# Query bias by accumulating DMAs on the staged rows, and four key and value tiles staged beside the ranking, in a relational graph attention kernel

## The chip, the cores and the metric

The kernel runs on one core of a Trainium2 chip. The metric is the device time of one execution in microseconds, the median of three runs for the kernel before.

## The reference

A layer of relation-aware graph attention with residual and layer norm. There are N = 6250 nodes with 256 features, E = 100000 edges, each with a source, a destination and one of R = 5 relations, and H = 4 heads of 64:

```
Q, K, V = x @ W[r] + b[r]            for each relation r: (R, N, 256) each, weights 256 x 256
score[e] = sum(Q[rel, dst] * K[rel, src]) / 8          per head
alpha[e] = softmax of score over the edges with the same (dst, rel)
out[n]   = sum over edges with dst n of alpha[e] * V[rel, src]
result   = layernorm(x + out + bias)
```

All is float32.

## The kernel before

Five engines have a program each, written as straight-line code, and meet through semaphores. All orders below are written out by hand; only the places of TensorE's turnings come from a small planner.

**Products.** Nodes are cut into NT = 49 tiles of 128 (the last has 106). TensorE (loop at L625) works through NO = 392 chunks, numbered o. The first NOQ = 147 are queries: three chunks a tile (two of 512 columns, one of 256, for the five relations' 1280 columns). The other 245 are keys and values: five chunks of 512 a tile, one for each relation. A chunk is two float32 products over the 256 features (L642), each recorded as two instructions. At a query tile's first chunk TensorE also turns the next tile of x (`turn_x`, L569), which ScalarE copies to SBUF. Chunks go round four PSUM banks, so chunk o waits for the eviction of chunk o - 4.

**Query bias.** Each of the first OA = 138 chunks begins with a product of three rows of ones with the bias, split into three bf16 rows (L639). GpSimd makes this split at the start (L429 to L434), SP moves the three rows into place (L505). ScalarE then evicts the chunk with a copy (`evict`, L787). The chunks from OA on have no bias product: VectorE evicts them and adds a bias spread over the partitions (L1182 for queries, L1188 for keys and values).

**Staging.** Query rows of a tile are collected in `stage_q` (two slots) and SP stores them to `q_tab` with one DMA of 640 KB (L523); key and value rows are collected in `stage` (two slots) and ScalarE's queue stores them to `kv_tab`, 1280 KB a tile (L805). The query weights come first in ScalarE's queue (L776), then the ten key and value weights (L778, L779), then ScalarE begins its first copy.

**Sort and ranking.** Meanwhile VectorE sorts the edges by destination and relation with a bitonic network of 320 min/max steps (L1007), plus seven pairs of sign steps and a last pair of copies (L1018). Fifteen times TensorE turns the keys (`turn_keys`, L579). The planner (L119 to L142) places each turning behind the chunk at which TensorE, with 3.7, 3.5 and 1.9 steps of the sort per chunk, should be when the sort gets there; here the fifteen lie at chunks 32 to 103. Then VectorE ranks (`ranks`, L1108), during which TensorE gives it one prefix sum (`prefix`, chunk OP = 133), makes first indices and begins to evict at chunk 138.

**Query rows by segment.** The ranking gives a list of (node, relation) segments. GpSimd stores the ranks and tables (L439 to L444), gathers the list (L447), waits until all query rows are stored, and gathers 288 times 128 query rows into a ring of 13 slots (L459). SP stores each to `q_seg` (L515). Gather j also waits until a share of the key and value chunks is evicted: `done_chunks` (L379) asks for (j - 72) * 245 / 288 of them (EASE = 72). Beside the chunks from Z = 144 on VectorE makes the index arrays in steps (`indices`, L1021), TensorE casts and shifts rows (chunks Z + 5 and Z + 8), and in `turn_same` (L614), once for each of the 26 chunks from Z + 13 on, it turns flags that ScalarE has repeated (L812, L814) and ScalarE copies the result (L830) before it repeats the next.

**Edge loop.** When all stores have landed, VectorE signals `s_ready` (L1203), and the loop over the edges begins: gathers of key/value rows (L477), scores, softmax, sums, and at the end the layer norm.

Of the kernel before, what the change touches and what calls it, by code (L numbers as in the profile page):

```python
# [5 lines left out]
P = 128  # L6


def gnn_kernel(nc, x, src, dst, etype, Wq, bq, Wk, bk, Wv, bv, bias, out):
# [4 lines left out]
    N, C = x.shape  # L14
# [107 lines left out]
    OS = None  # L122
    for o in range(NO):
        pe_at += (3.7, 3.5, 1.9)[o % QC] if o < NOQ else 2.6
# [15 lines left out]
    assert OP not in turn_at and OP > max(turn_at)  # L140

    Z = NOQ - 3  # L142
    assert OS < OA < NOQ and Z + 15 + NCK + 4 < NO, Z

    ctx = ExitStack()
    with ctx:
# [40 lines left out]
        b3 = cut(R * C // 2)[0:3].bitcast(bf16)  # L187
# [7 lines left out]
        bq_sb = stage[:, 1, 0:R * C]  # L195
# [13 lines left out]
        bias_in, bias_r = cut(C)[0:R], cut(C)[0:R]  # L209
        bias_hi, bias_mid, bias_lo = (cut(C // 2)[0:R].bitcast(bf16) for _ in range(3))  # L210
        ones3 = cut(P // 2)[0:3].bitcast(bf16)
# [82 lines left out]
        s_bin, s_split, s_b3 = sem("s_bias_in"), sem("s_bias_split"), sem("s_bias_rows")  # L294
# [9 lines left out]
        s_qout = [sem("s_qout0"), sem("s_qout1")]  # L304
# [78 lines left out]

        def wait_pq_out(eng):
            for i in range(PQ):
                eng.wait_ge(s_pqout[i], 16 * len(range(i, NQ, PQ)))
# [17 lines left out]
        def _(pool):  # L404
# [7 lines left out]
            diagonal(ident, 0, -1)  # L412
# [13 lines left out]
            c(nc.gpsimd.memset(ones3[:], 1.0))  # L426
            nc.gpsimd.memset(eps_t[:], EPS).then_inc(s_const, 1)

            pool.wait_ge(s_bin, 16)  # L429
            c(nc.gpsimd.tensor_copy(bias_hi[:], bias_in[:]))  # L430
            c(nc.gpsimd.tensor_tensor(bias_r[:], bias_in[:], bias_hi[:], ALU.subtract))
            c(nc.gpsimd.tensor_copy(bias_mid[:], bias_r[:]))
            c(nc.gpsimd.tensor_tensor(bias_r[:], bias_r[:], bias_mid[:], ALU.subtract))
            nc.gpsimd.tensor_copy(bias_lo[:], bias_r[:]).then_inc(s_split, 1)  # L434

# [16 lines left out]
            pool.wait_ge(s_qout[0], 16 * (NT // 2 + 2))  # L452
            pool.wait_ge(s_qout[1], 16 * (NT // 2))
# [36 lines left out]
        def _(sp):  # L490
# [12 lines left out]
            sp.wait_ge(s_split, 1)  # L503
            for j, part in enumerate((bias_hi, bias_mid, bias_lo)):
                sp.dma_start(b3[j:j + 1, :].rearrange("o (u c) -> o u c", c=C), part[:]).then_inc(s_b3, 16)  # L505
            for u, b in ((0, bv), (1, bk)):
# [59 lines left out]
        def _(pe):  # L566
# [58 lines left out]
            for o in range(NO):  # L625
# [24 lines left out]
                if o == OP:  # L650
                    prefix()
# [818 lines left out]
```

## Time and profile before

| | us |
|---|---|
| median of 3 runs | 2312.66 (2307.2 to 2314.29) |
| profiled execution | 2310.86 |
| its span | 2309.1 |
| PE / PE weight loads / DVE busy | 1719.6 / 1142.2 / 1630.5 |
| ACT / POOL busy | 1033.3 / 1138.7 |
| granted TensorE clock, mean share | 0.929 |
| DMA moved | 555.34 MB, 241 GB/s |

PE is TensorE, DVE is VectorE, ACT is ScalarE, POOL is GpSimd; SPq, ACTq and POOLq are the DMAs that the engines issue. An engine's busy time is the sum over its instructions. A row of the timeline has the start, the duration, the engine, the line, the operation, output and inputs with their shapes, and in brackets how long the engine stood idle before and what released it ("issue" and "remote" where the profile shows no releaser). All times are microseconds from the start of the span. Most SBUF arrays are cuts of one tensor called `region`, so rows are told apart by their lines.

### The profile page before, as it was taken

The numbers are of one execution on the slowest core, as the hardware profiler recorded it, in microseconds if no ns is written. First come the engines' busy times: TensorE is split into PE (matmuls) and PEld (weight loads), VectorE is DVE, ScalarE is ACT, GpSimd is POOL, SyncE is SP. The second block draws the span as 40 slices with busy tenths as digits, with TensorE's granted clock in tenths as the row PEclk, the third lists the DMA queues.
The fourth block names the chain that finished last, engine by engine and source line by source line (L and its number), as shares of the span: only waits on it lengthen the run. The fifth ranks groups of instructions, "written<-read, shape, count | busy, mean of one in ns | idle before, by whom it ended". The sixth has DMA issues, their size and how long they took to land.

```text
span 2309.1 us, 33166 instructions
## 1 busy us (share of the span) xinstructions
PE 1719.6 (74%) x7565; PEld 1142.2 (49%) x7565; DVE 1630.5 (71%) x4177; ACT 1033.3 (45%) x4003; POOL 1138.7 (49%) x1215
## 2 busy tenths in 40 slices
PE   6999994299999993577676667666767666767645
PEld 2444441034444442366565556555656555556534
DVE  8888982034333433688888878888878888878857
ACT  2322310020000000166776767776777777767644
POOL 1000037646666205666666666666666666666205
PEclk9999996699999996798999999999999999999878
DMA  6333337769999637988888888888888888888306
GB/s 202 124 120 113 138 134 245 215 220 320 331 327 336 228 149 252 291 280 276 275 276 283 277 282 278 273 285 272 275 285 274 278 283 275 269 284 275 117 1 205
DMA packets 339496, 555.34 MB, mean 241 GB/s; under 512 B 44045, under 2 KB 238831, under 8 KB 339298
## 3 DMA queue, kind: packets, MB, share of 16 engines
q0 software_dynamic: 80880, 256.60, 34.9%
q1 hardware_dynamic: 222180, 228.67, 30.9%
q10 hardware_dynamic: 36238, 67.94, 8.2%
q8 instruction: 61, 1.00, 0.2%
q14 instruction: 137, 1.12, 0.2%
HBM read 412.09 MB, written 140.94 MB: 240 GB/s over the span
## 4 chain that ended last, share of the span: by engine, by line
PE 32%; issue 20%; DVE 19%; POOL 13%; another core or an unknown queue 6%; ACT 5%; DMA 2%; SPq 1%; DVEq 1%; ACTq 0%; POOLq 0%
PE sums L642 20%; POOL region L477 13%; PE sums L706 6%; DVE region L1007 5%; PE pairs L718 3%; ACT region L891 3%; DVE region L1279 2%; DVE region L1221 2%; ACT acc L909 1%; DVE region L1210 1%; SPq L541 1%; DMA region<-in_x 1%; DVE acc L1306 1%; DVEq L1297 1%
## 5 line engine op out<-in xcount | busy, mean ns | idle before, releaser
L477 POOL DMA_INDIRECT region<-kv_tab,kvidx x831 | 804.6, 968 | 582.2 <-issue 200.4
L642 PE MATMUL sums<-region,acc 128*128 128x512 f32 (+2 forms) x1568 | 691.0, 586 | 5.0 <-DVE region L1182 3.3
L891 ACT ACTIVATE region<-region 128x64 f32<-128x64 f32 x2392 | 661.8, 346 | 0.8
L706 PE MATMUL sums<-region 128*128 128x131 f32 x3328 | 464.9, 297 | 185.7 <-issue 149.3
L706 PEld LDWEIGHTS sums<-region 128*128 128x128 f32 x3328 | 433.5, 207 | 242.6 <-issue 196.6
L718 PE MATMUL pairs<-region 128*128 128x256 f32 x1664 | 430.4, 402 | 162.3 <-issue 99.6
L642 PEld LDWEIGHTS sums<-region,acc 128*128 128x128 f32 (+1 forms) x1568 | 287.1, 192 | 312.5 <-issue 289.8
L718 PEld LDWEIGHTS pairs<-region 128*128 128x128 f32 x1664 | 314.9, 200 | 226.7 <-issue 166.4
L1188 DVE TENSOR_TENSOR region<-sums,region 128x512 f32<-128x512 f32 (+1 forms) x245 | 166.3, 690 | 349.5 <-PE sums L642 166.8
L459 POOL DMA_INDIRECT region<-q_tab,region x288 | 274.8, 954 | 157.7 <-DVE region L1188 77.2
L909 ACT COPY acc<-sums 128x256 f32 x832 | 303.8, 365 | 107.4 <-remote 57.9
L1221 DVE TENSOR_TENSOR region<-region,pairs 128x512 f32<-128x512 f32 x416 | 278.8, 673 | 41.3 <-remote 28.3
L1227 DVE TENSOR_REDUCE region<-region 128x16 f32<-128x1024 f32 x208 | 252.2, 1212 | 0.6 <-issue 0.2
L868 ACT COPY region<-bank 128x128 f32<-128x128 f32 x26 | 6.9, 266 | 511.5 <-PE bank L685 442.6
L1279 DVE TENSOR_SCALAR region<-iota_f,nrel 128x131 f32<-128x131 f32 x832 | 201.9, 311 | 42.3 <-remote 31.9
L1007 DVE TENSOR_TENSOR region<-region 128x512 f32<-128x512 f32 x292 | 188.9, 689 | 5.1
L796 ACT COPY region<-sums 128x512 f32<-128x512 f32 x138 | 71.1, 515 | 209.7 <-PE sums L642 209.7
L1306 DVE TENSOR_TENSOR acc<-acc,region 128x2 f32 x832 | 127.6, 153 | 20.6 <-ACT region L917 6.6
L439 POOL DMA_DIRECT2D rel_tab<-region x1 | 0.8, 768 | 245.8 <-DVE region L1124 245.8
L1210 DVE TENSOR_SCALAR region<-region,part_f 128x512 f32<-128x512 bf16 x208 | 110.9, 533 | 10.9 <-DMA region<-rel_tab 10.3
L1288 DVE TENSOR_TENSOR region<-region 128x256 f32<-128x256 f32 x234 | 95.0, 415 | 1.0 <-ACT region L882 1.0
L1231 DVE TENSOR_TENSOR_SCAN region<-PEN,region 128x128 f32<-128x128 bf16 x52 | 24.0, 462 | 100.8 <-issue 84.6
(246 smaller groups left out, 966.8 us busy)
## 6 DMA issues: line engine op xcount, KB each, us to landing
region<-q_seg SPq DMA_DIRECT2D x832, 128.0 KB
kv_tab<-region ACTq DMA_DIRECT2D x48, 1280.0 KB
q_seg<-region SPq DMA_DIRECT2D x288, 128.0 KB
q_tab<-region SPq DMA_DIRECT2D x48, 640.0 KB
region<-rel_tab SPq DMA_DIRECT2D x208, 128.0 KB
region<-kv_tab,kvidx POOLq DMA_INDIRECT x831
region<-in_x SPq DMA_DIRECT2D x96, 128.0 KB, 3.2
out<-region SPq DMA_DIRECT2D x48, 128.0 KB, 2.7
```

The lines of the kernel that those rows point to most:

```text
L459: pool.indirect_dma_start(pq[:, j % PQ, :], None, q_tab, bass.IndirectOffsetOnAxis(ap=seg_list[:, j:j + 1], axis=0)).then_inc(s_pq[j % PQ] ...
L477: pool.indirect_dma_start(ring_row[:, a:a + 2 * C], None, kv_tab, bass.IndirectOffsetOnAxis(ap=kvidx[:, t:t + 1], axis=0)).then_inc(s_got[ ...
L642: done = nc.tensor.matmul(bank[o % 4][0:n, 0:w], acc[:, k, t * P:t * P + n], w_sb[:, k, :, :].rearrange("p u c -> p (u c)")[:, c0:c0 + w], ...
L706: done = nc.tensor.matmul(bank[i][:, h * W:(h + 1) * W], ring_v[:, i, spot(q), h * P:(h + 1) * P], oneh[:, q % 2, i, :], start=True, stop= ...
L718: done = nc.tensor.matmul(qk[:, i, :], oht[:, s % 2, i * P:(i + 1) * P], qring[:, s % QS, i, :], start=True, stop=True)
L891: done = nc.scalar.activation(ring_v[:, i, spot(q), h * D:(h + 1) * D], ring_v[:, i, spot(q), h * D:(h + 1) * D], ACT.Copy, scale=alT[:, h ...
L909: nc.scalar.copy(acc[:, :, bass.ds(at[(q % 2) * SB + i] + 1, P)], bank[i][:, 0:2 * W].rearrange("p (h n) -> p h n", h=2)[:, :, 0:P]).then_ ...
L1007: nc.vector.tensor_tensor(to[:, :, half, :], one, other_half, ALU.max if half else ALU.min).then_inc(s_sort, 1)
L1188: nc.vector.tensor_tensor(stage[0:n, t % 2, c0:c0 + w], bank[o % 4][0:n, 0:w], b_sb[0:n, c0:c0 + w], ALU.add).then_inc(s_evD, 1)
L1221: nc.vector.tensor_tensor(prod[:, two, :], ring_k[:, two, spot(s), :], qk[:, two, :], ALU.mult).then_inc(s_mul, 1)
L1227: nc.vector.tensor_reduce(sc[:, (s // PERC) % 2, :, g:g + SB].rearrange("p h g -> p g h"), prod.rearrange("p i (h d) -> p i h d", h=H), AX ...
L1279: done = nc.vector.tensor_scalar(oneh[:, q % 2, i, :], iota_f[:, 1:W + 1], nrel[:, t:t + 1], None, ALU.is_equal)
```

## The change

The bias products and what prepared them go. The query bias is spread over the partitions in SBUF by five DMAs (`bq_sb`). ScalarE evicts every query chunk, into one of three slots. When a tile's three chunks are evicted, GpSimd issues a DMA that adds `bq_sb` to the staged rows (`accum_op=ALU.add`); when that has landed, SP stores them. The first EARLY = 4 key and value tiles (20 chunks) are evicted by ScalarE too, into six slots of 512 columns, which are the query slots cut up; each chunk gets its bias by an accumulating DMA from `b_sb` and is stored by SP alone. VectorE evicts from OA = 167 on. The planner's costs become 3.1, 2.9 and 1.5, which puts the turnings at chunks 39 to 122 and the prefix sum at 134; the index work begins from Z = OA - 3 = 164. The key and value weights are loaded by ScalarE's queue at the query chunks 8, 11, 14, 17 and 20, the broadcast bias of keys and values by SP at query tile 1. TensorE starts when the identity is ready. In `done_chunks` NOQ - OA is now -20; EASE stays 72.

```diff
-        pe_at += (3.7, 3.5, 1.9)[o % QC] if o < NOQ else 2.6
+        pe_at += (3.1, 2.9, 1.5)[o % QC] if o < NOQ else 2.6
...
-        elif OS is None and pe_at >= sort_at + 100:
-            OS = o
-    OA = QC * (OS // QC + 1)
-    OP = OS - 3
-    Z = NOQ - 3
+        elif OP is None and pe_at >= sort_at + 30:
+            OP = o
+    EARLY = 4
+    SLOTS = 6
+    OA = NOQ + R * EARLY
+    Z = OA - 3
...
+        slot_q = [stage_q[:, 0, :], stage_q[:, 1, :], stage[:, 1, 0:R * C]]
+        early = [slot_q[u][:, v * CH:(v + 1) * CH] for u in (1, 2, 0) for v in range(2)]
...
@ GpSimd
+            pool.wait_ge(s_bq, 16 * R)
+            for t in range(NT):
+                n = nodes(t)
+                wait_evicted(pool, QC * (t + 1) - 1)
+                pool.dma_start(staged_q(t), bq_sb[0:n, :], accum_op=ALU.add).then_inc(s_added[t % 3], 16)
+            pool.wait_ge(s_b, 16 * 2 * R)
+            for o in range(NOQ, OA):
+                t, c0, w = chunk(o)
+                e = NT + o - NOQ
+                wait_evicted(pool, o)
+                pool.wait_ge(s_added[e % 3], 16 * (e // 3))
+                pool.dma_start(early[early_slot(o)], b_sb[:, c0:c0 + w], accum_op=ALU.add
+                               ).then_inc(s_added[e % 3], 16)
             pool.wait_ge(s_ranks, 1)
...
@ SP
-                wait_evicted(sp, QC * (t + 1) - 1)
+                wait_added(sp, t)
                 for lo, hi in parts(t):
                     sp.dma_start(q_rows[t * P + lo:t * P + hi, :, :],
...
+            for o in range(NOQ, OA):
+                t, r = (o - NOQ) // R, (o - NOQ) % R
+                wait_added(sp, NT + o - NOQ)
+                sp.dma_start(kv_rows[t * P:(t + 1) * P, r, :], early[early_slot(o)]
+                             ).then_inc(s_early[early_slot(o)], 16)
...
@ TensorE
-                if o < OA:
-                    nc.tensor.matmul(bank[o % 4][0:n, 0:w], ones3[0:3, 0:n],
-                                     b3[0:3, c0 - 2 * R * C:c0 - 2 * R * C + w], start=True, stop=False)
...
@ ScalarE, evict(o)
-                if o < NOQ and o % QC == 0 and t >= 2:
-                    act.wait_ge(s_qout[t % 2], 16 * (t // 2))
+                if o < NOQ and o % QC == 0 and t >= 3:
+                    act.wait_ge(s_qout[t % 3], 16 * (t // 3))
+                if o >= NOQ:
+                    k = early_slot(o)
+                    if o < NOQ + SLOTS:
+                        wait_q_out(act, (1, 2, 0)[k // 2])
+                    if o >= NOQ + SLOTS:
+                        act.wait_ge(s_early[k], 16 * ((o - NOQ) // SLOTS))
...
@ VectorE
-            for o in range(OS, NO):
+            for o in range(OA, NO):
```

## Rows read from the trace of the kernel before

**Rows 1.** Windows, whole core: busy time of each engine, clock, DMA.

```profile
17.00:250.00 233.00, 225.97 (x716) 104.92 (x716) 208.68 (x323) 67.71 (x148) 0.00 (x0) 1.00 0.38 130
250.00:325.00 75.00, 72.39 (x212) 32.53 (x211) 72.60 (x87) 21.12 (x47) 5.22 (x6) 1.00 0.37 133
358.00:461.00 103.00, 27.04 (x42) 10.15 (x42) 10.84 (x14) 4.45 (x20) 73.54 (x77) 0.60 0.74 224
471.00:872.00 401.00, 398.29 (x941) 174.10 (x940) 161.03 (x230) 11.46 (x52) 183.82 (x194) 1.00 0.80 277
875.00:2309.00 1434.00, 959.59 (x5565) 803.70 (x5565) 1148.96 (x3469) 926.22 (x3730) 840.03 (x880) 0.92 0.81 257
```

**Rows 2.** Timeline at the end of the front part, GpSimd.

```profile
875.32 0.94 POOL L477 DMA_INDIRECT region<-kv_tab,kvidx  x1 [108.19 <-DVE region L1203]
```

**Rows 3.** Chain that ended last, by line, whole span.

```profile
PE sums L642 20%; POOL region L477 13%; PE sums L706 6%; DVE region L1007 5%; PE pairs L718 3%; ACT region L891 3%; DVE region L1279 2%; DVE region L1221 2%; ACT acc L909 1%; DVE region L1210 1%; SPq L541 1%; DMA region<-in_x 1%; DVE acc L1306 1%; DVEq L1297 1%
```

**Rows 4.** Timeline, VectorE's evictions of key and value chunks.

```profile
334.64 0.69 DVE L1188 TENSOR_TENSOR region<-sums,region 128x512 f32<-128x512 f32 x1 [1.01 <-issue]
...
357.95 0.69 DVE L1188 TENSOR_TENSOR region<-sums,region 128x512 f32<-128x512 f32 x1
...
800.61 0.69 DVE L1188 TENSOR_TENSOR region<-sums,region 128x512 f32<-128x512 f32 x1 [1.03 <-PE sums L642]
...
870.99 0.69 DVE L1188 TENSOR_TENSOR region<-sums,region 106x512 f32<-106x512 f32 x1 [1.03 <-PE sums L642]
```

**Rows 5.** Timeline in the slow stretch, several engines.

```profile
399.86 0.26 PE L620 MATMUL bank<-ident,region 1*128 1x1 f32 x1
...
415.57 0.27 ACT L830 CAST XF<-bank 128x129 bf16<-128x129 f32 x1 [16.16 <-issue]
...
427.47 0.69 DVE L1188 TENSOR_TENSOR region<-sums,region 128x512 f32<-128x512 f32 x1 [16.81 <-issue]
...
453.76 0.95 POOL L459 DMA_INDIRECT region<-q_tab,region  x1 [0.30 <-issue]
461.36 0.95 POOL L459 DMA_INDIRECT region<-q_tab,region  x1 [6.65 <-DVE region L1188]
```

**Rows 6.** Timeline from the sort's end to the first query gather.

```profile
250.41 0.69 DVE L1111 TENSOR_SCALAR region<-region 128x1024 int32<-128x1024 int32 x1
...
317.27 0.80 POOL L441 DMA_DIRECT2D base_tab<-region  x1 [56.58 <-DVE region L1164]
...
324.99 2.22 DVE L1182 TENSOR_TENSOR region<-sums,region 128x512 f32<-128x512 f32 x4
...
337.87 1.12 POOL L459 DMA_INDIRECT region<-q_tab,region  x1 [3.31 <-DMA region<-seg_tab,region]
```

**Rows 7.** Timeline of the start.

```profile
14.76 1.04 DVE L985 SCALAR_TENSOR_TENSOR region<-region 128x800 uint16<-128x800 int32 x1 [5.02 <-DMA region<-in_dst]
...
17.12 7.34 DVE L1007 TENSOR_TENSOR region<-region 128x512 f32<-128x512 f32 x11
...
21.04 0.60 PE L639 MATMUL sums<-region 3*128 3x512 bf16 x1 [8.86 <-DMA region<-region]
```

**Rows 8.** Timeline of TensorE over one query tile, bias products.

```profile
98.11 0.39 PE L639 MATMUL sums<-region 3*128 3x512 bf16 x1
...
100.56 0.39 PE L639 MATMUL sums<-region 3*128 3x512 bf16 x1
...
102.79 0.28 PE L639 MATMUL sums<-region 3*128 3x256 bf16 x1
...
104.06 0.39 PE L639 MATMUL sums<-region 3*128 3x512 bf16 x1
```

**Rows 9.** Groups of instructions, 0 to 760 us: the bias products.

```profile
L639 PE MATMUL sums<-region 3*128 3x512 bf16 x138 | 48.7, 353 | 8.9 <-DMA region<-region 8.9
```

**Rows 10.** DMA queues in 17 to 250 us, and issues of the whole run.

```profile
q1 hardware_dynamic: 12126, 28.85, 36.0%
...
seg_tab<-region POOLq DMA_DIRECT2D x1, 512.0 KB, 3.0
```

More of the change, by code:

```diff
@@ L186, in gnn_kernel @@
         b_sb = cut(2 * R * C)
-        b3 = cut(R * C // 2)[0:3].bitcast(bf16)
+        bq_sb = cut(R * C)
         XS = 4
@@ L193, in gnn_kernel @@
         stage = cut(2 * 2 * R * C).rearrange("p (s w) -> p s w", s=2)
[L195 removed]
+        slot_q = [stage_q[:, 0, :], stage_q[:, 1, :], stage[:, 1, 0:R * C]]
+        early = [slot_q[u][:, v * CH:(v + 1) * CH] for u in (1, 2, 0) for v in range(2)]
+        assert NT % 3 == 1
         keys = [cut(F), cut(F)]
@@ L293, in gnn_kernel @@
         s_b, s_bq = sem("s_b"), sem("s_bq")
-        s_bin, s_split, s_b3 = sem("s_bias_in"), sem("s_bias_split"), sem("s_bias_rows")
+        s_ident = sem("s_ident")
+        s_added = [sem(f"s_added{i}") for i in range(3)]
+        s_early = [sem(f"s_early{i}") for i in range(SLOTS)]
         s_bias = sem("s_bias")
@@ L303, in gnn_kernel @@
         s_kvout = [sem("s_kvout0"), sem("s_kvout1")]
-        s_qout = [sem("s_qout0"), sem("s_qout1")]
+        s_qout = [sem(f"s_qout{i}") for i in range(3)]
         s_dve = sem("s_dve")
@@ L382, in done_chunks, with staged_q, wait_added, wait_q_out @@
             return NOQ - OA + done if done > 0 else 0
+        def staged_q(t):
+            return slot_q[t % 3][0:nodes(t), :]
+        def wait_added(eng, e):
+            eng.wait_ge(s_added[e % 3], 16 * (e // 3 + 1))
+        def wait_q_out(eng, u):
+            eng.wait_ge(s_qout[u], 16 * (NT // 3 + (2 if u == 0 else 0)))
+        def early_slot(o):
+            return (o - NOQ) % SLOTS
+        def wait_early_out(eng, slots):
+            for i in slots:
+                eng.wait_ge(s_early[i], 16 * len(range(i, OA - NOQ, SLOTS)))
         def wait_pq_out(eng):
@@ L451, in _ @@
             pool.wait_ge(s_list, 16 * BLK)
-            pool.wait_ge(s_qout[0], 16 * (NT // 2 + 2))
-            pool.wait_ge(s_qout[1], 16 * (NT // 2))
+            for u in range(3):
+                wait_q_out(pool, u)
             for j in range(NQ):
@@ L502, in _ @@
                 load_x(t)
[L503 to L506, printed above, removed]
-                for q in range(R):
-                    sp.dma_start(b_sb[:, (2 * q + u) * C:(2 * q + u + 1) * C],
-                                 b[q:q + 1, :].broadcast_to([P, C])).then_inc(s_b, 16)
-            for q in range(R):
-                sp.dma_start(bq_sb[:, q * C:(q + 1) * C], bq[q:q + 1, :].broadcast_to([P, C])).then_inc(s_bq, 16)
             def keep_queries(j):
@@ L643, in _ @@
                                             w_sb[:, k, :, :].rearrange("p u c -> p (u c)")[:, c0:c0 + w],
-                                            start=(k == 0 and o >= OA), stop=(k == KC - 1))
+                                            start=(k == 0), stop=(k == KC - 1))
                 done.then_inc(s_proj, 1)
@@ L1196, in _ @@
             dve.wait_ge(s_evD, NO - OA)
-            dve.wait_ge(s_kvout[0], 16 * (NT // 2 + 2 * R))
-            dve.wait_ge(s_kvout[1], 16 * (NT // 2))
-            dve.wait_ge(s_qout[0], 16 * (NT // 2 + 2))
-            dve.wait_ge(s_qout[1], 16 * (NT // 2))
+            wait_early_out(dve, range(SLOTS))
+            dve.wait_ge(s_kvout[0], 16 * ((NT - EARLY) // 2 + 2 * R))
+            dve.wait_ge(s_kvout[1], 16 * ((NT - EARLY) // 2))
+            for u in range(3):
+                wait_q_out(dve, u)
             wait_pq_out(dve)
```

79 lines of the change are left out of this document (34 added, 45 removed).

## The prediction

> **What bounds the kernel now.** Read first the windows of the whole core [rows 1]: they cut the run into five stretches. In the first (17 to 250 us) VectorE is 90% busy with the bitonic sort and TensorE 97% busy with query products; in the second (250 to 325) VectorE ranks the sorted edges while TensorE goes on with queries. The third (358 to 461) is odd: TensorE is busy 27 of 103 us, VectorE 11, the granted clock is 0.60, which is 1.2 GHz for most of it, and only GpSimd works on steadily. The fourth (471 to 872) is TensorE at 99% with key and value products. The fifth, 1434 us, is the edge loop, which the change doesn't touch; it starts when the last key/value rows have landed [rows 2]. The chain of waits gives the query, key and value products (L642) the largest single share, 20% of the span, and the sort 5% [rows 3]. So only the time of the hand-over at 875.0 us can move.
>
> What ends the front part late is seen by following it backwards. From 461 us to the last eviction at 870.99, TensorE sets the pace: 1.717 us for a key/value chunk of 512 columns ((870.99 - 800.61) / 41 steps between the two rows) [rows 4]. Before that stands the slow stretch. There GpSimd gathers query rows without a pause, a gather every 1.25 us, and each key/value chunk takes 16 to 17 us: VectorE's eviction at 427.47 stands behind 16.81 us of idleness, ScalarE's copy of the turned flags at 415.57 behind 16.16 us, though the little product that it waits for began at 399.86 [rows 5]. I cannot name what holds TensorE's signals back, but the rows show what ends it: at 453.76 GpSimd issues its 92nd gather, the next needs key/value chunk 17 (`done_chunks`, (j - 72) x 245 / 288), and 8 us after this pause chunks run at full pace again. The stretch therefore starts with the first gather (337.87 [rows 6]) and has the length that the gate gives it.
>
> **The change, part by part.**
>
> *Start.* TensorE began its first query product at 21.04, 8.86 us after it could have, for the three bias rows; VectorE waited 5.02 us for the edges, until 14.76 [rows 7]. After: no bias rows, and the ten key and value weight loads leave ScalarE's queue until chunks 8 to 20. TensorE needs the identity, one x tile and the query weights; I take 9 us, bounded by 6 and 14, since ScalarE still issues ten DMAs and loads its table. The edges share the queues with 2.5 MB less: they can land no sooner than VectorE now begins to wait (14.76 - 5.02 = 9.7) and no later than now, so the sort starts 0 to 5 us sooner; I take 2.9.
>
> *The bias product.* Of a query tile's three chunks it takes, start to start, 2.45, 2.23 and 1.27 us [rows 8]; one costs 353 ns busy on average [rows 9]. Without it the middle chunk should cost what a key/value chunk does, 1.72, the first that plus its two transposes (2.13), the short one half (0.87): 4.7 us a tile instead of 5.95. 46 tiles x 1.2 = 57 us of TensorE work goes.
>
> *Who is late next.* The sort. It has 320 steps at 0.665 us ((7.34 - 0.69) / 10) and ends at 250.41 from a start at 17.12 [rows 6, 7]: 213 us of steps, 2 for the last copies, the rest 19 us of hand-overs to TensorE, which the new places of the fifteen turnings don't shorten. TensorE reaches the first turning some 15 us early and idles there; from then to the last turning it has 82 chunks (27.3 tiles) for 152 us of sort. So the sort hides everything as long as a tile takes no more than 5.5 us, and ends 2.9 us sooner, at 247.5. Most of the 57 us is not gain but waiting.
>
> *The accumulating DMAs.* Per tile GpSimd now issues a 640 KB add, SP waits for it, then stores; a stage is taken again three tiles later. The trace has no such DMA. Nearest are GpSimd's 512 KB store, 3.0 us to landing, and SP's queue, 28.85 MB in 36% of 16 x 233 us, which is 21.5 GB/s per DMA engine [rows 10]. One pass of 640 KB is then 1.9 us of all engines, two passes (the old value is read as well) 3.8. Beside the present 36% x 5.95 = 2.1 us this makes 4.0 to 5.9 us a tile. Landing after 4 to 9 us, plus 2 us of evictions, 1 of GpSimd's issue and 5 of the store, over three stages: 4.0 to 5.7. With TensorE's 4.7 the tile lies between 4.7 and 6.0; I take 4.9, because GpSimd's store landed as fast as a plain copy can. The Trainium skill (DMA: Bandwidth & Descriptors, Rules for kernel authors) says that an accumulating DMA reads its destination and writes it later; by that rule the two-pass end would hold and the time would be the second rival's. No row here shows it.
>
> *Behind the sort.* 24 query chunks, 8 tiles x 4.9 = 39, end at 287; then 20 key/value chunks, staged by ScalarE in six slots, each with an add of 256 KB and a store. TensorE alone would need 1.72 each, the DMA engines by the prices above 1.5 to 2.3; I take 1.85, so the last is evicted at 324.5. VectorE finishes ranking and its first indices 74.6 us after the sort (324.99 - 250.41 [rows 6]), at 322, and finds chunk 21 nearly ready. In the kernel before the first key/value chunk was evicted at 334.64 [rows 4]: 20 chunks and 10 us of lead.
>
> *The moved gathers.* GpSimd issues in order. The store of the ranks (L439), which leaves while VectorE still ranks, the block tables and the list now stand behind the last early add. From the block tables to the first gather were 337.87 - 317.27 = 20.6 us [rows 6]; add 0.8 for the rank table and 1.4 for the last add: the first gather comes at about 347, 9 us later than now. Behind it SP's stores wait as before.
>
> *The gate.* Its rule in key/value chunks is unchanged, but now more chunks are done, so GpSimd runs free for longer. It stops at gather 72 + 1.18k, k the chunks done. Full pace lasts some 18 us into the free run (the 10th chunk's eviction starts at 357.95 [rows 4], the next ones are late); by then, 365, k is about 38 (before: 10). With 16.5 us for each further chunk, 347 + 1.25 x (72 + 1.18k) is met at k = 46, t = 505. Then 199 chunks x 1.717 = 342, plus 11 of stalls and 5 for the turnings left (by the same sum the present 228 chunks leave 19 of 410.6 us): the last eviction at 863, against 871.7. The 20 early chunks are worth 34 us and lengthen the free run by 20 x 1.18 x 1.25 = 29. That is the heart of the forecast: **8 us** of 2310.9 for the profiled run, that is 2302.4. The median shown is 1.8 us above the profiled time, so I say **2304**.
>
> **Rivals.**
>
> *Second: the adds bound the tile (slower).* For it: the sort's window already holds 0.38 of the DMA engines' time [rows 1]; against: the queues have idle time in every tile. At 6.0 us a tile TensorE comes to the last turning 27.3 x 0.5 = 13 us late, the eight tiles behind it take 9 more, 20 early chunks at 2.3 another 9: 31, all on the first gather. 2302.4 + 31, by the median 2335; halfway, at 5.6 us and 2.15, it is +15, 2319. It turns slower than before when a tile passes 5.4 us or so.
>
> *Third: the last query tile.* It has 106 rows, its add is not split as SP's stores are. If only two DMA engines carried its 543 KB, at 21.5 GB/s that is 12.6 us, or 25 in two passes; chunks 5 and 6 of the early ones and the third add wait for it. It costs 9 to 20 us: about 2316. The Trainium skill (same page, Why a DMA increments its semaphore by 16 and not by 1) gives this very rule, the largest divisor up to 16, and an exception for some direct copies from GpSimd. No run here shows which holds.
>
> *Fourth: the slow stretch is gone.* If the 16 us per chunk comes from something that the new order avoids, TensorE's 225 chunks at 1.72 with 25 us of turnings end near 740 to 780: 2190 to 2230. Against it: all that surrounds the stretch in the rows (unpaused gathers, turnings with ScalarE) is still there.
>
> *Fifth: nothing arrives.* The hand-over stays at 875 because a later first gather eats the lead to the last microsecond: 2311 to 2313.
>
> **Numbers.** A measurement of this kernel tells a difference from none at about 0.3%, 7 us. Forecast 0.44 (own range 2295 to 2312: 0.31 faster, 0.12 same, 0.01 slower); second 0.30 (0.27 slower, 0.03 same); third 0.08 (half same, half slower); fourth 0.08 (faster); fifth 0.10 (0.09 same, 0.01 slower). Together faster 0.39, same 0.28, slower 0.33. The range runs from 2280 to 2340: it leaves out the fourth case and a tail of the second.
>
> **What would show it.** Right: the sort's last copies near 247; query tiles 4.7 to 5.1 us apart with TensorE idle before the first turning; first gather at 345 to 350; evictions 16 us apart until the gate near gather 125, around 505; then 1.72 us a chunk; edge loop of 1434 us. A tile period above 5.5 or a first gather beyond 358 speaks for the second, a gap of over 8 us around the fifth early chunk for the third, a slow stretch under 60 us for the fourth. I am wrong altogether if the edge loop changes its length, or if GpSimd's adds slow the sort's steps beyond 0.665 us.

## The result and the profile after

The changed kernel takes 2334.43 us, the median of ten runs (2328.8 to 2338.84), where the kernel before took 2313.21 beside it. The ratio is 1.0093 (95% interval 1.008 to 1.0106): slower by 0.9%, where 2304 and a small gain were forecast. The number is that of the second rival, 2335, in which the accumulating DMAs bound the tile; that it fits so closely is in part luck, as shown below. The kernel before measured 2313 us in some of the sessions below and 2294 to 2307 in others, so what is compared are ratios within a session, and times inside traces.

Windows of the whole core, the changed kernel; columns as in [rows 1], stretches cut at the same events:

```profile
17.00:250.00 233.00, 204.71 (x679) 112.02 (x677) 204.26 (x317) 73.63 (x165) 34.73 (x40) 0.96 0.97 257
250.00:325.00 75.00, 67.57 (x186) 32.92 (x186) 71.99 (x86) 21.59 (x47) 18.68 (x20) 0.98 0.98 244
345.00:380.00 35.00, 33.53 (x88) 14.73 (x87) 24.27 (x39) 6.43 (x29) 19.91 (x22) 1.00 0.67 219
408.00:554.00 146.00, 38.38 (x55) 13.95 (x55) 6.51 (x11) 6.58 (x30) 94.85 (x101) 0.58 0.65 195
554.00:891.00 337.00, 335.86 (x775) 146.34 (x776) 136.17 (x195) 2.90 (x13) 147.99 (x156) 0.99 0.78 274
899.00:2329.00 1430.00, 956.76 (x5565) 801.43 (x5565) 1149.12 (x3467) 924.84 (x3730) 837.95 (x880) 0.92 0.81 258
```

Two things differ from [rows 1]. In the first two stretches the DMA engines are busy 0.97 and 0.98 of the time (before: 0.38 and 0.37), while they move only twice the bytes (257 for 130 GB/s): they are full without being fast. This alone does not slow the kernel: early0 below has 0.97 in the first stretch as well and takes as long as the kernel before. And the slow stretch, TensorE busy 38 of 146 us at a granted clock of 0.58, that is 1.2 GHz for most of it, has grown. The full-pace stretch (554 to 891) is shorter than before (471 to 872). The edge loop is what it was, 1430 for 1434 us.

Timeline of the hand-over and of the way to it, GpSimd:

```profile
343.06 0.86 POOL L461 DMA_DIRECT2D region<-region  x1 [2.16 <-DMA region<-region]
...
344.17 0.86 POOL L468 DMA_DIRECT2D base_tab<-region  x1
...
351.69 0.52 POOL L471 DMA_DIRECT2D base_row<-base_tab  x1 [6.13 <-DMA seg_tab<-region]
...
367.79 1.35 POOL L486 DMA_INDIRECT region<-q_tab,region  x1 [3.47 <-DMA region<-seg_tab,region]
...
899.22 0.95 POOL L504 DMA_INDIRECT region<-kv_tab,kvidx  x1 [105.80 <-DVE region L1227]
```

These answer to [rows 2] and [rows 6]: the block tables leave at 344.17 (before 317.27), the first query gather at 367.79 (before 337.87), the edge loop starts at 899.22 (before 875.32). So the hand-over (the start of the edge loop) is 23.9 us later, the edge loop 3.4 us shorter (1430.4 for 1433.8, to the end of the span), and the span 20.5 us longer. VectorE in the slow stretch and at the end, beside [rows 4, 5]:

```profile
424.26 0.69 DVE L1211 TENSOR_TENSOR region<-sums,region 128x512 f32<-128x512 f32 x1 [16.11 <-remote]
441.09 0.69 DVE L1211 TENSOR_TENSOR region<-sums,region 128x512 f32<-128x512 f32 x1 [16.14 <-remote]
457.90 0.69 DVE L1211 TENSOR_TENSOR region<-sums,region 128x512 f32<-128x512 f32 x1 [16.12 <-issue]
...
894.31 0.69 DVE L1211 TENSOR_TENSOR region<-sums,region 106x512 f32<-106x512 f32 x1 [1.02 <-PE sums L665]
```

Evictions stand 16.8 us apart there, as in the kernel before. Intervals of over 8 us between two evictions, called late below, are 11 now, where the kernel before has 7.

### The profile page after: what moved, and what is told of

It is laid out like the page before. It is cut to its first block, busy times and chain, and to the rows that moved or that the text cites. A ratio compares the mean times of both kernels' runs of the same rounds, so it can differ in the third digit from the quotient of the medians.

```text
span 2329.6 us, 32984 instructions
## 1 busy us (share of the span) xinstructions
PE 1675.4 (72%) x7427; PEld 1136.2 (49%) x7427; DVE 1612.1 (69%) x4148; ACT 1044.6 (45%) x4032; POOL 1192.9 (51%) x1278
## 3 DMA queue, kind: packets, MB, share of 16 engines
q0 software_dynamic: 90800, 293.85, 42.9%
## 4 chain that ended last, share of the span: by engine, by line
PE 25%; issue 19%; POOL 15%; DVE 13%; DMA 9%; another core or an unknown queue 8%; ACT 7%; SPq 3%; DVEq 1%; ACTq 0%; POOLq 0%
PE sums L665 17%; POOL region L504 14%; PE sums L730 5%; DMA region<-region 3%; DVE region L1037 3%; ACT region L921 3%; DMA q_tab<-region 2%; DVE region L1303 2%; PE pairs L742 2%; SPq L569 2%; ACT acc L939 1%; DMA region<-in_x 1%; DVE region L1245 1%; DVE region L1234 1%
## 5 line engine op out<-in xcount | busy, mean ns | idle before, releaser
L730 PE MATMUL sums<-region 128*128 128x131 f32 x3328 | 458.0, 294 | 185.9 <-issue 145.2
L730 PEld LDWEIGHTS sums<-region 128*128 128x128 f32 x3328 | 426.8, 204 | 242.1 <-issue 191.2
L665 PEld LDWEIGHTS sums<-region,acc 128*128 128x128 f32 (+1 forms) x1568 | 296.8, 196 | 345.6 <-issue 287.0
L1211 DVE TENSOR_TENSOR region<-sums,region 128x512 f32<-128x512 f32 (+1 forms) x225 | 152.4, 690 | 390.6 <-PE sums L665 195.1
L826 ACT COPY region<-sums 128x512 f32<-128x512 f32 (+1 forms) x167 | 85.8, 528 | 228.9 <-DMA q_tab<-region 112.9
L454 POOL DMA_DIRECT2D region<-region x49 | 43.0, 879 | 244.3 <-ACT region L826 244.3
L1234 DVE TENSOR_SCALAR region<-region,part_f 128x512 f32<-128x512 bf16 x208 | 111.4, 536 | 12.3 <-DMA region<-rel_tab 10.6
```

Source lines behind the costliest of these rows:

```text
L665: done = nc.tensor.matmul(bank[o % 4][0:n, 0:w], acc[:, k, t * P:t * P + n], w_sb[:, k, :, :].rearrange("p u c -> p (u c)")[:, c0:c0 + w], ...
L730: done = nc.tensor.matmul(bank[i][:, h * W:(h + 1) * W], ring_v[:, i, spot(q), h * P:(h + 1) * P], oneh[:, q % 2, i, :], start=True, stop= ...
L1211: nc.vector.tensor_tensor(stage[0:n, t % 2, c0:c0 + w], bank[o % 4][0:n, 0:w], b_sb[0:n, c0:c0 + w], ALU.add).then_inc(s_evD, 1)
```

## The experiments

Two questions were open: what the accumulating DMAs cost, and why 20 chunks of lead bring nothing. In the diffs, `-` is the kernel named first. The table gathers what the traces show. "Free" is the number of query gathers that the gate lets pass at the moment of the first one, EASE + 1 + k x 288 / 245, with k the key and value chunks evicted by then, the one in hand included. "Late" counts the intervals of over 8 us between VectorE's evictions before 600 us, "excess" is their sum less 1.72 us for each. The edge loop, which no run changes, is 1413 to 1422 us long in the two sessions whose kernel before takes 2294 and 2297 us and 1430 to 1435 us in the others, so times inside traces are compared up to its start only.

| kernel | ratio | first gather | free | late, excess us | last eviction | edge loop starts |
|---|---|---|---|---|---|---|
| before | 1 | 337.9 | 75 | 7, 94 | 871.0 | 875.3 |
| after | 1.0093 | 367.8 | 111 | 11, 153 | 894.3 | 899.2 |
| plain_copies | 0.999 | 343.6 | 106 | 10, 140 | 872.3 | 877.2 |
| early0 | 1.0001 | 340.0 | 78 | 7, 99 | 872.1 | 877.0 |
| after_early2 | 1.0015 | 345.2 | 92 | 8, 116 | 872.6 | 877.5 |
| after_ease24 | 0.9799 | 368.8 | 63 | 6, 85 | 828.8 | 833.7 |
| before_ease24 | 0.9717 | 341.0 | 27 | 2, 26 | 809.3 | 813.6 |
| after_ease8 | 0.9715 | 365.0 | 47 | 5, 63 | 803.7 | 808.6 |
| after_ease_m16 | 0.968 | 367.8 | 23 | 2, 26 | 774.6 | 802.1 |
| early2_ease8 | 0.9664 | 342.4 | 27 | 2, 23 | 787.4 | 792.6 |
| before_ease8 | 0.9634 | 339.4 | 11 | 0 | 785.6 | 789.9 |
| early0_ease8 | 0.9634 | 341.3 | 15 | 1, 7 | 786.7 | 791.8 |
| late_turnings | 0.9997 | 339.4 | 75 | 8, 76 | 871.5 | 875.8 |
| ring4 | 1.0086 | 340.2 | 77 | 0 | 775.2 | 892.1 |
| direct_gathers | 0.9577 | 339.2 | 75 | 0 | 774.8 | 779.1 |
| after_direct | 0.9448 | 368.5 | 111 | 0 | 742.5 | 747.4 |

### The adds made plain copies

```diff
-                pool.dma_start(staged_q(t), bq_sb[0:n, :], accum_op=ALU.add).then_inc(s_added[t % 3], 16)
+                pool.dma_start(staged_q(t), bq_sb[0:n, :]).then_inc(s_added[t % 3], 16)
```

Made from the changed kernel, the same in the early adds. It leaves the addition out: the bias overwrites the staged rows.

> The changed kernel with its 69 adding DMAs made plain copies of the same bytes from the same places at the same points (the bias overwrites the staged rows instead of being added). Theory T (an adding DMA costs the 16 DMA engines two passes, and this binds the query tile at 5.6 us): share of the DMA engines in 90 to 250 us falls from 0.98 to about 0.7, tile period to 4.5 to 4.9 us, landing of the 640 KB DMA from 6.8 to 3.5 to 4.5 us, first query gather from 367.8 to 345 to 350, total about 2310. Rival R (any extra 640 KB hop through GpSimd's queue makes the ring of three stages too slow, whatever it costs the engines): period stays at 5.3 to 5.6, total 2325 to 2335.

The ratio is 0.999 (0.9972 to 1.0007): without the price of the adds the loss is gone, but the forecast gain does not come either. The DMA engines' share in 90 to 250 us falls from 0.98 to 0.66, as theory T had it, but not its tile period: GpSimd's query DMAs stand 5.65 us apart there, and 5.72 with adds. So the adds do not set the pace of a query tile while the sort runs. In the eight tiles behind the sort they do: 4.55 us with copies, 5.30 with adds. DMA queues of 90 to 250 us, packets, MB and share of 16 engines, and the issues with their landing time, first the changed kernel:

```profile
q0 software_dynamic: 4075, 18.57, 58.8%
q1 hardware_dynamic: 8247, 22.32, 38.7%
...
region<-region POOLq DMA_DIRECT2D x28, 640.0 KB, 6.4
q_tab<-region SPq DMA_DIRECT2D x28, 640.0 KB, 5.2
```

and with plain copies:

```profile
q1 hardware_dynamic: 7776, 21.24, 38.0%
q0 software_dynamic: 3920, 17.86, 27.3%
...
region<-region POOLq DMA_DIRECT2D x28, 640.0 KB, 3.8
q_tab<-region SPq DMA_DIRECT2D x27, 640.0 KB, 3.3
```

GpSimd's queue moves nearly the same bytes, 18.57 and 17.86 MB, but as adds they take 58.8% of all engines' time and as copies 27.3%. Per engine that is 18.57 MB / (0.588 x 160 us x 16) = 12.3 GB/s for 25.5, and for one DMA of 640 KB 0.588 x 160 / 28 = 3.4 us of all engines for 1.6. An add costs the DMA engines twice what a copy does. That is what a pass to read the destination and one to write it would cost, and the Trainium skill (DMA: Bandwidth & Descriptors, Rules for kernel authors) says that an accumulating DMA reads its destination and writes it later; it gives that as a rule on races, and the price is the trace's. Everything beside the adds lands later too: the store to `q_tab` in 5.2 us for 3.3. Issue is dearer as well, in the groups of instructions of the two pages:

```profile
L454 POOL DMA_DIRECT2D region<-region x49 | 43.0, 879 | 244.3 <-ACT region L826 244.3
```

against, with plain copies,

```profile
L454 POOL DMA_DIRECT2D region<-region x49 | 26.2, 534 | 251.5 <-ACT region L826 251.5
```

(879 ns for 534 on average). In the early chunks ScalarE stands behind the add and the store. Its timeline in the changed kernel:

```profile
325.24 0.59 ACT L826 COPY region<-sums 128x512 f32<-128x512 f32 x1 [1.51 <-DMA kv_tab<-region]
327.25 0.59 ACT L826 COPY region<-sums 128x512 f32<-128x512 f32 x1 [1.42 <-DMA kv_tab<-region]
```

and with plain copies, where TensorE sets the pace for this stretch of them:

```profile
301.23 0.58 ACT L826 COPY region<-sums 128x512 f32<-128x512 f32 x1 [1.13 <-PE sums L665]
302.94 0.58 ACT L826 COPY region<-sums 128x512 f32<-128x512 f32 x1 [1.13 <-PE sums L665]
```

The twenty stores of early chunks leave 2.04 us apart with adds and 1.61 without. Of the 29.9 us by which the first gather is later, plain copies give back 24.2 (367.8 - 343.6).

### Fewer early tiles: none, and two

```diff
-    EARLY = 4
+    EARLY = 0
```

> The changed kernel with EARLY = 0: no key and value chunk staged beside the ranking, VectorE evicts from chunk 147 on, query bias still by adding DMAs. If the 20 early chunks are what delays the first gather (GpSimd's in-order queue), the first gather comes when the tables and list are ready after the ranking, 321.5 + 20.6 = about 342 to 346, some 22 to 25 us sooner; the free run of gathers is then as long as before the change, and the total 2310 to 2318. If they were worth their time, the total rises to 2350 or more (20 chunks x 1.72 = 34 us put behind, less the later start).

> The changed kernel with EARLY = 2: two key and value tiles beside the ranking in place of four, EASE 72. Adds explain the loss if it falls with the number of early adds: with none the ratio was 1.000, with 20 it was 1.009; 10 should give 1.003 to 1.006, the first gather near 350 to 356. A rival in which the loss comes with the first early tile already (the stages taken over from the queries, the wait for the last query tile) gives 1.009 with 10 as well, and a first gather beyond 362.

With no early tile (the ratio is 1.0001, 0.998 to 1.0021) the changed query bias costs nothing and brings nothing, though its 49 query adds are the changed kernel's: the sort's last copy stands at 253.0 for 249.3 us, the first gather at 340.0. With two the ratio is 1.0015 (0.9999 to 1.0031), below the 1.003 to 1.006 that a cost in proportion to the adds would give, and far from the rival's 1.009. The block tables tell why: they leave at 321.0 us with no early adds, at 321.8 with ten and at 344.2 with twenty. The first ten are over when VectorE has ranked (the last early add leaves at 320.4 us); the second ten stand wholly in GpSimd's way. The first gather of after_early2, 345.2 us, is sooner than the 350 to 356 expected, for the same reason: the cost starts where the ranking ends, it does not grow with each add.

### The length of the free run

```diff
-    EASE = 72
+    EASE = 24
```

> The kernel before with EASE = 24 instead of 72. Theory G: without the long unpaused run the slow stretch of 103 us shrinks below 40 us, total 2210 to 2270. Rival H: within 10 us of 2312.

> The changed kernel with EASE = 24 instead of 72: gather j waits for (j - 24) x 245 / 288 key and value chunks, so GpSimd's first unpaused run of query gathers is about 60 shorter. Theory G (the slow stretch, 16 us per chunk, lasts as long as GpSimd's gathers run without a pause): it shrinks from about 150 us to about 70 or less, and the total falls by 50 to 100 us. Rival H (the slow stretch comes from the turnings with ScalarE in that window under any gathering): its 26 turnings stay slow and the total moves by less than 10 us, or rises because gathers end later.

> The kernel before with EASE = 8. EASE = 24 left two late evictions (29 us over 13 us each or more) and 2251 us. Theory G (length of the unpaused gathers sets the slow stretch): no eviction later than 8 us beside the turnings, total 2225 to 2245; the gathers then end some 15 to 20 us before the last eviction. If the total rises above 2251, the gathers' own end or their DMAs have become the bound.

> EARLY = 0 with the query bias by adding DMAs, and EASE = 8. With the slow stretch gone, TensorE's earlier end of the queries counts: first eviction 328.7 against 334.6 in the kernel before, so 3 to 8 us below the run with EASE = 8 alone. If it is the same or slower, the bias by adding DMAs brings nothing even there.

The constant of the gate is worth far more than the change: EASE = 24 makes the kernel before 2.8% faster and EASE = 8 3.7% (0.9634, 0.9604 to 0.9665), with no late eviction left. In the changed kernel EASE = 24 brings less, 0.9799 (0.976 to 0.9838) against 0.9717 (0.9678 to 0.9756) for the kernel before, since 63 gathers still run free there and 27 in the kernel before. The constant alone beats both kernels. With EASE = 8 the bias by adds without early tiles (early0_ease8) is level with the kernel before, where 3 to 8 us were hoped for.

### The turnings moved out of the slow stretch

```diff
-                if Z + 13 <= o < Z + 13 + NCK:
-                    turn_same(o - Z - 13)
+                if Z + 13 + LATE <= o < Z + 13 + LATE + NCK:
+                    turn_same(o - Z - 13 - LATE)
```

From the kernel before, LATE = 120, and likewise ScalarE's copies and repeats.

> The kernel before, EASE = 72, with the 26 turnings (TensorE turns, ScalarE copies and repeats) moved 120 chunks back, behind the unpaused gathers. Theory S (TensorE's signals arrive up to 15 us late while GpSimd gathers without a pause; a turning makes TensorE and ScalarE wait for each other once a chunk, so a chunk costs the whole delay): without turnings four chunks are in flight, a chunk costs 4 us or less in that stretch, the late evictions of 16 us go, total 2240 to 2285. Rival P (TensorE itself is slowed, or each chunk is held for 16 us whatever it does): the 16 us stay, total within 10 us of 2312.

The turnings now run from 663 to 718 us, and the time does not change: 0.9997 (0.9985 to 1.001). From 380 to 430 us there is no ScalarE work at all, TensorE is busy 18.15 us and the clock is 0.61. So the turnings with ScalarE do not make the stretch, and theory S has fallen. But rival P, in which the 16 us stay, has not come true either: the late evictions, eight of them, now stand 11.2 us apart instead of 16.8. The turnings make each late chunk dearer by half; without them more chunks pass in the same time, and the free run ends after 102 gathers instead of 92.

### Fewer gathers in flight

```diff
-                if j >= PQ:
-                    pool.wait_ge(s_pqout[j % PQ], 16 * (j // PQ))
+                if j >= RQ:
+                    pool.wait_ge(s_pqout[j % RQ], 16 * (j // RQ))
```

From the kernel before, RQ = 4 slots of the ring in use instead of 13 (SP's side likewise).

> The kernel before, EASE = 72, with 4 instead of 13 slots for the gathered query rows. GpSimd then waits for a store's landing before nearly each gather, so short pauses come by themselves, and far fewer DMAs are queued. If the late signals come from the queued-up DMAs or from GpSimd's unbroken issuing, the evictions of 16 us go and the total falls to 2230 to 2280, unless the gathers, now paced by latency (some 8 us for 4, 2 us each, 288 x 2 = 576 us), end after the last eviction and hold the end: then about 2350. If neither is the cause, evictions of 16 us stay.

The first 71 gathers take 1.89 us each on average for 1.28 before, in bursts between which GpSimd is idle for up to 3.9 us. No eviction is late, and the last comes at 775 us, 96 us sooner. But now the gathers are the bound: the 288th leaves at 886.5 and the ratio is 1.0086. So the stretch hangs on how densely gathers are issued or on how many are in flight at once, of which ring4 changes both, and not on how many the gate has let pass (77).

### Direct DMAs in place of the indirect gathers

```diff
-                pool.indirect_dma_start(pq[:, j % PQ, :], None, q_tab,
-                                        bass.IndirectOffsetOnAxis(ap=seg_list[:, j:j + 1], axis=0)
+                pool.dma_start(pq[:, j % PQ, :], q_tab[(j % 240) * P:(j % 240 + 1) * P, :]
                                         ).then_inc(s_pq[j % PQ], 16)
```

From the kernel before (direct_gathers) and from the changed one (after_direct). Both fetch query rows other than the list's.

> The kernel before with GpSimd's 288 indirect gathers of query rows replaced by direct DMAs of 128 rows from q_tab, of the same size, in the same queue place and with the same waits (the rows are not those of the list, so the edge loop computes with wrong queries). If the slow stretch needs the indirect form, evictions stay 1.7 us apart from the first on, the last comes before 790 and the ratio is 0.95 to 0.97. If it needs only GpSimd's unbroken row of DMAs or their traffic, six or more evictions are 10 us or more apart again and the ratio is 0.995 to 1.005.

> The changed kernel with GpSimd's 288 indirect gathers of query rows replaced by direct DMAs of the same size, as in direct_gathers (wrong query rows again). If the 20 early chunks are worth what TensorE saves by them and only the indirect gathers take it back, the first eviction stays near 336.5, the last comes at 336.5 + 225 x 1.72 + 18 = 741 (the 18 from direct_gathers: 774.8 - 336.1 - 245 x 1.72), the edge loop starts 34 us sooner than with direct_gathers (779) and the ratio is 0.941 to 0.946. If the lead is lost to something else as well (GpSimd's late start, 288 transfers that the DMA engines can't carry sooner), the loop starts at 765 or later and the ratio is 0.953 or above.

Windows of 380 to 430 us, first the kernel before, then ring4, then direct_gathers:

```profile
380.00:430.00 50.00, 12.41 (x18) 4.60 (x18) 2.08 (x3) 1.97 (x9) 37.81 (x41) 0.57 0.71 207
```

```profile
380.00:430.00 50.00, 49.19 (x132) 21.47 (x131) 22.57 (x26) 10.78 (x49) 25.48 (x27) 1.00 0.78 265
```

```profile
380.00:430.00 50.00, 49.19 (x129) 21.42 (x130) 22.72 (x27) 10.79 (x49) 26.49 (x49) 1.00 1.04 373
```

In the same 50 us direct_gathers issues 49 DMAs from GpSimd where the kernel before issues 41, moves 373 GB/s for 207, keeps the DMA engines full, and TensorE runs on at 49 of 50 us with the clock at 1.00. So neither traffic as such nor the number of GpSimd's DMAs holds the chunks back; the stretch needs GpSimd's row of indirect ones (0.95 us each, a fresh one every 1.25). What about them does it is not shown: GpSimd is also busy for 37.81 of 50 us in the stretch, and for 25.48 and 26.49 in the two kernels without it. The ratio is 0.9577.

With the stretch gone, the change is worth what its chunks promise: after_direct starts the edge loop at 747.4 us, 31.7 sooner than direct_gathers (34 were expected), though its first gather is 29 us later. The two ratios, from different sessions, are 0.9448 (0.9432 to 0.9464) and 0.9577 (0.9552 to 0.9601).

### Both together: early tiles with a short free run

> The changed kernel with EASE = 8 (from gather 32 on a gather waits for key and value chunks). Theory A (adds cost the gathers 24 us, the long run of unpaused gathers costs the rest, and with both counted TensorE's 20 chunks of lead come through where no gather run stands in the way): the first gather stays near 368, VectorE's first eviction near 337, at most two or three evictions are 10 us or more apart, the last eviction comes at 337 + 225 x 1.72 + 40 = 765 or a little sooner, and the run takes 0.955 to 0.965 of the kernel before, level with or ahead of the kernel before at EASE = 8 (0.963). Theory B (the lead is lost anyway, since 288 gathers that begin 30 us later and follow the gate end later): last gather at 790 or later, ratio 0.97 to 0.98, as the pair at EASE = 24 (0.980 against 0.972) had it.

> The changed kernel with EASE = -16: with 20 chunks evicted before the first gather, this lets 8 gathers run free, as many as EASE = 8 does in the kernel before. Theory A: no eviction is 10 us or more apart, last eviction near 337 + 225 x 1.72 + 25 = 750, last gather within 15 us of it, ratio 0.95 to 0.957. Theory B (the early key and value tiles are worth nothing in themselves): ratio 0.963 or above, as the kernel before at EASE = 8.

> The changed kernel with EARLY = 2 and EASE = 8. The ten early adds were hidden behind the ranking, and the short run of free gathers takes most of the slow stretch away: if both hold together, at most one eviction is 10 us or more apart, the last eviction comes at 330 + 235 x 1.72 + 45 = 779 and the ratio is 0.955 to 0.962, ahead of the kernel before at EASE 8 (0.963). If the slow stretch comes back whenever chunks are already done at the first gather (18 gathers run free with this setting, 8 in the kernel before), three or more evictions are 10 us apart and the ratio is 0.966 or above.

EASE = 8 and -16 in the changed kernel (the gate capped at the 245 chunks), EASE = 8 with two early tiles. Each time the theory that held out a gain over before_ease8 (0.9634) failed and its rival's ratio came: 0.9715, 0.968 and 0.9664. The last two are level with before_ease8 within their intervals (0.9651 to 0.9709 and 0.9643 to 0.9685, against 0.9604 to 0.9665), and the rival for early2_ease8 had three or more evictions 10 us apart, where two came. In the first kernel five evictions are late, in the others two. In after_ease_m16 the last eviction is 11 us sooner than in before_ease8 (774.6 for 785.6), but the last gather leaves at 794.4 for 772.8 and the loop waits for the gathers: a first gather 28 us late is now itself the bound.

Among the kernels with indirect gathers, 13 slots and the turnings in their place, the excess grows with the "free" column, but for the three with 23 and 27. Excess over free is 1.25 us for before, 1.38 for after, 1.32 for plain_copies, 1.27 for early0 and after_early2, 1.35 for after_ease24, 1.34 for after_ease8, and 0.85 to 1.1 for the three with 23 or 27 free and for late_turnings; with 15 and 11 free the excess is 7 and 0 us. Each gather that the gate lets pass ahead costs the chunks about one gather's time, as if they stood behind it. This is a relation between columns of the table, not a mechanism.

**What stays open.** What in a row of indirect gathers holds the chunks. The traces at least show who is held, and it is not TensorE. Every product of every chunk is in them (1568 rows, four for each of 392 chunks), so each eviction can be set beside the product that it waits for. In late_turnings the eviction at 409.81 is that of chunk 165, whose product ended at 376.87, 33 us before. VectorE stands idle with work ready, TensorE has all four banks full, and it begins the next chunk 0.06 us after that eviction ends:

```profile
409.81 0.69 DVE L1189 TENSOR_TENSOR region<-sums,region 128x512 f32<-128x512 f32 x1 [10.51 <-issue]
410.56 2.07 PE L643 MATMUL sums<-region,acc 128*128 128x512 f32 x2 [7.42 <-issue]
```

In the kernel before the eviction at 427.47 comes 24 us after its product (403.42), and ScalarE's copy at 415.57 some 15 us after the little product that it waits for. The lateness also outlasts the gathers. The end of the stretch in the kernel before:

```profile
452.65 16.80 SPq L515 DMA_DIRECT2D q_seg<-region  x13
453.76 0.95 POOL L459 DMA_INDIRECT region<-q_tab,region  x1 [0.30 <-issue]
460.40 0.69 DVE L1188 TENSOR_TENSOR region<-sums,region 128x512 f32<-128x512 f32 x1 [15.34 <-remote]
470.23 0.69 DVE L1188 TENSOR_TENSOR region<-sums,region 128x512 f32<-128x512 f32 x1 [9.14 <-remote]
471.13 0.69 DVE L1188 TENSOR_TENSOR region<-sums,region 128x512 f32<-128x512 f32 x1 [0.21 <-PE sums L642]
```

GpSimd's free run ends at 453.76 and only two gathers follow before 471, yet the eviction at 470.23 is late once more; what goes on without a pause until 469.5 is SP's stores of the gathered rows. Between two late evictions 16.8 us apart SP mostly issues 12 of these stores, and 8 between two that are 11.2 us apart. That makes SP's stores behind the gathers a rival to the gathers themselves which no run separates: direct_gathers and ring4 change both (SP issues 36 stores in 380 to 430 us before, 50 and 27 there). The Trainium skill (SBUF — State Buffer, SBUF: two separate sides) describes a lock of SBUF ports that VectorE and GpSimd share, in which the second to come waits for as long as the other's instruction lasts. That does not account for these rows: a gather occupies GpSimd for 0.95 us with 0.3 us behind it, and an eviction stands off while thirteen or so pass; ScalarE is late like VectorE. Gathers spaced apart without ring waits, and gathers without the stores, were not tried.

## Why the prediction was wrong, point by point

- **Direction and size.** Two steps of the forecast failed: the price of the accumulating DMA, which made the kernel slower, and the gate's equation, without which there would have been no gain to forecast (see *The gate*). For the price I took one pass, 1.9 us of all engines for 640 KB, "because GpSimd's store landed as fast as a plain copy can". That was an argument from another operation: a store to HBM says nothing of an addition. It measured 3.4 us, near the upper bound of two passes (3.8). The rival built on that bound gave 2335 where 2334.4 came, but this is luck: it laid 31 us on the first gather and kept the forecast's gate, where the first gather came 20.8 us later than forecast and the gate's error added the rest. Nor did the adds bind the tile where it said so, beside the sort.
- *Start.* Right for TensorE (first query product at 9.31 us, forecast 9), wrong for the sort: it starts at 16.57, 0.6 us sooner and not 2.9, since the edges still land only at 14.20.
- *The bias product.* Right: two tiles' first transposes stand 4.52 us apart (100.59 and 105.11), forecast 4.7. In 90 to 250 us a tile takes 5.7 us, but so it does with plain copies (5.65): there the sort's pace sets it, as the prediction's "who is late next" says.
- *Sort's end.* Forecast 247.5, seen 255.2 (the step behind the last copies). 4 us of it come with the adds: the last copy stands at 254.1, 253.0 in early0 and 249.9 in plain_copies. The sort was expected to hide the adds up to 5.5 us a tile; the steps themselves kept their 0.66 us ((7.94 - 0.69) / 11 in the first group of them), so the time went into the hand-overs to TensorE: VectorE stands idle for 24.5 us in the sort for 19.3 in the kernel before and 19.4 with plain copies.
- *Behind the sort.* By the forecast: 39.5 us to the last query eviction, 37.5 to the last early one, 22.5 to the first gather. Seen: 42.3 (to GpSimd's last query add at 297.5), 42.9 (to 340.4), 27.4, of which 3.7 is the slower landing of `seg_tab` (6.7 us for 3.0). With the sort's 7.7 the first gather is 7.7 + 2.8 + 5.4 + 4.9 = 20.8 us later than the forecast's 347. The first three are the second rival's terms, which it had at 13, 9 and 9; the last it did not have. Against plain copies the adds delay the first gather by 24.2 us and the start of the edge loop by 22.0 (899.2 - 877.2).
- *The gate.* The forecast put the start of the edge loop 8 us sooner, at 867. It came 32 us later than that: 22 are the adds', 10 are here (877.2 - 867). The form was right: the first wait for a chunk came after gather 131 (forecast 125), at 533 us. But the sum was too kind from the outset. Put to the kernel before, its equation is met at 453 us (337.87 + 1.25 x (72 + 1.18 x 17)), where the wait that ends the free run is over only at 461 [rows 5]; it left out the wait for the last late evictions. That is the whole forecast gain of 8 us, and putting the equation to the kernel before would have shown it. plain_copies bears it out. Its adds are cheap, its first gather leaves at 343.6 (3 us sooner than forecast), and its free run ends as forecast, with gather 128 at 504.2 (forecast 125, 505). The ratio is 0.999 all the same, since the chunks are not at full pace from there on: the next gather waits, and two more evictions are late, the second at 525.2:

```profile
514.86 0.94 POOL L486 DMA_INDIRECT region<-q_tab,region  x1 [9.73 <-DVE region L1211]
525.20 1.29 DVE L1211 TENSOR_TENSOR region<-sums,region 128x512 f32<-128x512 f32 x2 [10.60 <-PE sums L665]
```

- *What a late gather costs.* By the first gather 32 chunks were done; the forecast's sum implies about 28 (38 at 365 us, less 18 us at 1.72), and VectorE went on evicting while the gathers were late. 30 chunks more than before (32 - 2) let 36 gathers more run free; the late evictions' excess rose by 59 us. With 20 chunks fewer for TensorE (-34.4), 2 for its first eviction (336.6 for 334.6) and 3 less of other stalls, that gives the 23.3 us by which the last eviction moved (894.3 - 871.0).
- *Third rival:* refuted. The add of the last tile, 530 KB from 106 partitions, landed in 6.5 us, as fast as those of 128 partitions (6.8). *Fourth:* refuted, though its prize is real; direct_gathers took it (779 for the loop's start). The reading behind it, that something "holds TensorE's signals back", was off: TensorE's products were ready, and VectorE and ScalarE took them up late (*What stays open*). *Fifth:* that the lead is eaten to the last microsecond is what plain_copies showed (877.2 for 875.3); the changed kernel went past it.
- *Marks.* Of the two for the second rival, a tile above 5.5 us and a first gather beyond 358, both were met, but the first says nothing here, since plain copies meet it too. The row that tells is GpSimd's last early DMA, at 343.1 us for 322.7 with plain copies, and it was not among my marks; the queues' share is not it, since early0 has 0.97 in the first stretch and loses nothing.

## What to carry to other kernels

Price an accumulating DMA at two passes of the DMA engines, as measured here, and count whose transfers share them; an addition that looks free because GpSimd idles can fill all sixteen DMA engines. A lead gained in one stage is only worth what the next gate does with it: before adding work ahead of a gate, put the gate's equation to the kernel as it is, and vary the gate's constant first (here EASE = 8 brought 3.7%, the whole change -0.9%). And where an in-order engine issues both the new work and what the rest waits for, the new work is free only as long as it is over before that wait would end: ten early adds were, twenty were not.

## What the runs showed of the hardware

- Adding DMAs from SBUF to SBUF ran at 12.3 GB/s per DMA engine, plain copies of the same bytes at 25.5; 640 KB landed in 6.4 for 3.8 us, and GpSimd was busy 879 for 534 ns on the issue.
- Under a row of indirect gathers from GpSimd, one every 1.25 us, with SP's store of each, chunks came 16.8 us apart (11.2 without the turnings) and the granted clock fell to 0.57; under direct DMAs from the same queue at 1.8 times the bandwidth (373 for 207 GB/s), and under gathers at 1.89 us on average with pauses, they did not. VectorE evicted chunks up to 24 us after their product had ended (up to 41 without the turnings), while TensorE went on within 0.1 us of what it waited for. The cause is open.
- In the seven kernels with 13 slots, the turnings in place and 47 or more gathers allowed ahead, each such gather went with 1.25 to 1.4 us of late evictions.
